# Attention: the scores for the row maxima issued two pairs at a time, every fourth position, in place of one pair every second

**Profile.** One profiled execution on the slowest core, in us unless ns is written; L12 is line 12 of the kernel. 1 busy time (PEld: TensorE's weight loads), 2 busy tenths in 40 slices (PEclk: granted clock), 3 DMA queues, 4 the chain that ended last, 5 costly groups with the idle time before them and its releaser, 6 DMA issues.

```text
span 3620.6 us, 55259 instructions; the slowest of 8 cores (3564.8 to 3620.6 us)
## 1 busy us (share of the span) xinstructions
PE 3172.7 (88%) x15854; PEld 1324.8 (37%) x15854; DVE 1967.3 (54%) x2316; ACT 1981.9 (55%) x3211; POOL 1221.1 (34%) x798
## 2 busy tenths in 40 slices
PE   2446888888898889999998889999999999699999
PEld 2332333333233333333332334444444444244444
DVE  5766767766677677777776614444444444011111
ACT  4753778777788777777776754444444444000000
POOL 4005565665656656666665400000000000011110
PEclk9666999999999999999998999999999999799999
DMA  9874232332333321122125131111112221755554
GB/s 196 186 167 111 77 91 75 87 85 75 84 81 87 91 54 52 51 54 52 51 53 140 29 104 44 44 44 44 45 45 50 50 48 40 198 142 147 149 145 114
DMA packets 438425, 314.91 MB, mean 87 GB/s; under 512 B 361280, under 2 KB 385856, under 8 KB 438144
## 3 DMA queue, kind: packets, MB, share of 16 engines
q0 software_dynamic: 55152, 176.84, 17.8%
q1 hardware_dynamic: 366352, 117.76, 14.2%
q10 hardware_dynamic: 16640, 16.78, 1.5%
HBM read 232.03 MB, written 88.21 MB: 88 GB/s over the span
## 4 chain that ended last, share of the span: by engine, by line
PE 79%; ACT 8%; DMA 5%; issue 4%; DVE 2%; SPq 1%; ACTq 1%; POOL 0%; DVEq 0%; POOLq 0%
PE psF L565 14%; PE psF L542 13%; PE psF L604 12%; PE psF L595 12%; PE psF L636 12%; PE psF L556 8%; ACT arB L917 5%; PE psF L459 2%; DMA arB<-Wo 2%; PE psF L578 2%; PE psF L522 2%; PE psF L626 1%; DMA arC<-x 1%; SPq L386 1%; PE psF L431 1%
## 5 line engine op out<-in xcount | busy, mean ns | idle before, releaser
L754 DVE TENSOR_REDUCE smf<-psF 128x2 f32<-128x1024 f32 x1024 | 1248.9, 1225 | 503.6 <-PE psF L556 474.2
L917 ACT ACTIVATE arB<-psF 128x512 bf16<-128x512 f32 x2048 | 1147.4, 599 | 401.0 <-PE psF L542 381.5
L542 PE MATMUL psF<-arB 128*128 128x512 bf16 (+1 forms) x2048 | 807.7, 394 | 190.9 <-ACT arB L917 176.3
L565 PE MATMUL psF<-arB 128*128 128x512 bf16 x2048 | 783.5, 398 | 0.3 <-ACT arB L917 0.3
L604 PE MATMUL psF<-arB 128*128 128x512 bf16 x2048 | 485.5, 380 | 5.7 <-DMA arB<-wuT_d 5.7
L595 PE MATMUL psF<-arA,arB 128*128 128x512 bf16 x2048 | 484.0, 379 | 0.1
L636 PE MATMUL psF<-arB,arA 128*128 128x512 bf16 x2048 | 451.8, 381 | 29.8 <-DMA arB<-wdT_d 23.7
L795 DVE TENSOR_TENSOR arC<-psF,arC 128x512 f32<-128x512 f32 x256 | 177.0, 692 | 504.0 <-PE psF L604 465.9
L977 ACT ACTIVATE arC<-psF,smf 128x512 f32<-128x512 f32 x256 | 176.3, 689 | 495.9 <-PE psF L595 495.9
L556 PE MATMUL psF<-arB 64*128 64x512 bf16 x2048 | 422.6, 409 | 19.0 <-DVE smf L754 17.3
L542 PEld LDWEIGHTS psF<-arB 128*128 128x128 bf16 (+1 forms) x2048 | 201.8, 99 | 555.6 <-issue 480.5
(11 more groups left out here) (112 smaller groups left out, 2328.2 us busy)
## 6 DMA issues: line engine op xcount, KB each, us to landing
arC<-Wg POOLq DMA_DIRECT2D x64, 512.0 KB, 6.3
arC<-Wu POOLq DMA_DIRECT2D x64, 512.0 KB, 5.3
arC<-Wd POOLq DMA_DIRECT2D x64, 512.0 KB, 4.8
hqT_d<-p1b SPq DMA_DIRECT2D x32, 1024.0 KB, 6.2
arA<-hqT_d SPq DMA_DIRECT2D x32, 1024.0 KB, 9.7
arC<-x SPq DMA_DIRECT2D x32, 512.0 KB, 7.1
arC<-x POOLq DMA_DIRECT2D x32, 512.0 KB, 9.0
y<-arC POOLq DMA_DIRECT2D x32, 512.0 KB, 8.2
```

The costliest lines, as they stand in the source:

```text
L542: pe.matmul(bank(4 + g2 % 2), latE[half][0:rows, kt * 128:(kt + 1) * 128], qe(qb, p, half)[0:rows, :], start=True, stop=True).then_inc(*p_ ...
L565: pe.matmul(bank(6), latV[hu % 2][:, kt, :], pT[(32 * hu + kt) % 8], start=(kt == 0), stop=(kt == 31)).then_inc(*p_pv.up((hu, kt)))
L754: ve.tensor_reduce(mx[n % 2].rearrange("pp (x c) -> pp c x", c=8)[:, c, j * 2: j * 2 + 2], bank((k1 % 2) * 2, 2).rearrange("pp (h k) -> pp ...
L917: ac.activation(pT[g2 % 8], bank(4 + g2 % 2), AF.Exp).then_inc(*a_exp.up(g2))
```

**Old kernel.**

| what | before |
|---|---|
| time, median of 3 runs | 3607.94 us (3607.6 to 3616.03) |
| span of the profiled execution, slowest core | 3620.6 us |
| spans of the 8 cores | 3564.8 to 3620.6 us |
| TensorE matmul busy | 3172.7 us (88%) |
| VectorE busy | 1967.3 us (54%) |
| ScalarE busy | 1981.9 us (55%) |
| GpSimd busy | 1221.1 us (34%) |
| mean granted TensorE clock, slowest core | 0.937 |

**Computes.**

```
xn  = layernorm(x)                                  # x: 8 x 4096 x 1024
q   = xn @ Wq.T        (8 heads of 256)
lat = xn @ Wkv_down.T  (rank 64)
k, v = lat @ Wk_up.T, lat @ Wv_up.T                 # per head
attn = softmax(q k^T / 16) v ; attn = attn @ Wo.T
gate = silu(bitlinear(xn, w_gate)); up = bitlinear(xn, w_up)
ffn  = bitlinear(gate * up, w_down)                 # ternary weights, 8-bit activations
y    = x + attn + ffn
```

**Patch.** Before, at every second position, TensorE waits until VectorE has reduced the pair two back (the one that used the same two banks) and issues one pair. After, at every fourth position, it waits until VectorE has reduced the last pair issued, so that both buffers are free, and issues two pairs one behind the other, each with its own signal. The matmuls, their number, the banks and the reductions are the same; VectorE's program is unchanged.

```diff
--- before.py
+++ after.py
@@ -541,21 +541,21 @@
                     rows = 128 if half else LR + 1
                     pe.matmul(bank(4 + g2 % 2), latE[half][0:rows, kt * 128:(kt + 1) * 128], qe(qb, p, half)[0:rows, :],
                               start=True, stop=True).then_inc(*p_s2.up(g2))
-                if g % 2 == 0 and g < 2048:
-                    k1 = g // 2
-                    n, i = divmod(k1, 32)
-                    j, c = divmod(i, 8)
+                if g % 4 == 0 and g < 2048:
+                    n, i = divmod(g // 2, 32)
+                    j = i // 8
                     qb, p = divmod(n, 4)
-                    b = (k1 % 2) * 2
-                    if k1 >= 2:
-                        pe.wait_ge(*v_max.at(k1 - 2))
+                    if g >= 4:
+                        pe.wait_ge(*v_max.at(g // 2 - 1))
                     if i == 0 and n >= 2:
                         pe.wait_ge(*a_misc.at(("q", n)))
-                    for half in range(2):
-                        r = half * LR
-                        m = pe.matmul(bank(b + half), qe(qb, p, half)[r:r + LR, j * 128:(j + 1) * 128],
-                                      latE[half][r:r + LR, c * 512:(c + 1) * 512], start=True, stop=True)
-                    m.then_inc(*p_s1.up(k1))
+                    for k1 in (g // 2, g // 2 + 1):
+                        c = k1 % 8
+                        for half in range(2):
+                            r = half * LR
+                            m = pe.matmul(bank((k1 % 2) * 2 + half), qe(qb, p, half)[r:r + LR, j * 128:(j + 1) * 128],
+                                          latE[half][r:r + LR, c * 512:(c + 1) * 512], start=True, stop=True)
+                        m.then_inc(*p_s1.up(k1))
                 for e in misc_at.get(g, []):
                     shared(e)
                 for hu, kt in pv_units(g2):
```

**Outcome.** The edit cost 0.89% of the run time.

| what | before | after |
|---|---|---|
| time, median (4 runs each) | 3611.99 us | 3643.3 us (3635.48 to 3662.09) |
| ratio after to before | | 1.0089, 95% interval 1.0058 to 1.012 |
| first to last reduction of L754, median of the 8 cores | 1753.9 us | 1781.3 us |
| granted TensorE clock, 300 to 2000 us, over the 8 cores | 0.93 to 0.94 | 0.94 to 0.96 |

What follows compares the result with a forecast made beforehand. TensorE was taken to limit undisturbed stretches before, the 3.2 us loop after. 256 x 0.45 less 256 x 0.2 is 64 us lost, taken as 45 us after absorption: 3653 us, range 3575 to 3720.

Steps and rivals of the forecast that it cites:

- The pairs now wait for the reduction just ahead, so VectorE stands idle during each hand-over: At the new wait: double buffering is lost; about 0.2 us from VectorE's end to the next pair, 0.50 us to its reduction.
- The loop of two reductions and a hand-over: VectorE and TensorE, per group of four positions: 2.52 us reductions, 0.50 and about 0.2 us hand-over, 3.2 us in all.
- An undisturbed group at 2.6 or 2.8 us before, and about half of the groups disturbed: TensorE before the change: four positions take 2.6 or 2.8 us undisturbed; about half, disturbed, some 4 us; mean 3.45 us.
- The change removes half of the switches, 0.2 us a group: On TensorE: half of the switches between 128-row and 64-row matmuls go, saving 0.2 us per group of four positions.
- The strongest case for the other side: Most groups are disturbed, longer than 3.2 us, and keep 0.2 us each: about 3560 us; chance of faster 0.25.
- 256 undisturbed groups that lose 0.45 us each: Undisturbed half of the 512 groups: each goes from 2.6 or 2.8 us to the 3.2 us loop, 256 x 0.45.
- 256 disturbed ones that gain 0.2 us each: Disturbed half of the 512 groups: longer than the loop, each gains 0.2 us at most from fewer switches.
- some 20 us absorbed: In VectorE's loop: disturbances shorter than 0.6 us hide in the wait; a little absorbed, 64 us taken as 45 us.

**Why the prediction was right, and where its sum was not.**

**The main cause.** The kernel is 0.9% slower (1.0089, 1.0058 to 1.012) because the new wait asks for both buffers of score tiles for the maxima at once. VectorE then has nothing in hand while TensorE makes the next two pairs: 512 times, once a group of four positions (two pairs), at least 0.64 us pass between the end of one reduction and the start of the next, and no group gets under 3.0 us, where the undisturbed ones (those under 3.1 us before) mostly took 2.6 to 2.9 us. Two runs show it. With the pairs issued together but each waiting for the reduction two back, as before, the kernel took 0.9974 of the time before. With the pairs issued apart as before and only the new wait, it took 1.0276. The wait so costs 1.15% (1.0089 over 0.9974, about 41 us) with the pairs together and 2.8% (100 us) with them apart.

**"The pairs now wait for the reduction just ahead, so VectorE stands idle during each hand-over": right.** This was the step that gave the direction.

**The loop of two reductions and a hand-over, put at 3.2 us: 0.2 us too long.** The hand-over was put at 0.50 + 0.2 us and measured 0.49 + 0.15. The two reductions were put at 2.52 us, the time of two neighbours in the kernel before; there the second one still waited for its own pair. Where both pairs lie ready, two take 2.36 us. With the pairs apart and the same wait the two took 2.53 us and the floor was 3.17 us. Such floors are part of the 67 us by which issuing the pairs together relieves the wait (1.0276 to 1.0089): in the stage the two kernels are 74 us apart, and 35 us of it lie in the groups that were undisturbed before the change.

**An undisturbed group at 2.6 or 2.8 us before, and about half of the groups disturbed: right.** Of 511 groups 231 were under 3.1 us before and 265 were at 3.3 us or more, with a mean of 4.07 us.

**"The change removes half of the switches, 0.2 us a group": right for TensorE's own time, but in undisturbed groups nothing of it is kept.** A switch is the passage between 128-row and 64-row matmuls. Before, the steps into a pair and out of it took 0.31 + 0.32 us, 1.26 us for two pairs; two pairs together make 0.31 + 0.54 us, and 0.22 us for the step that has none now, 1.07 us: 0.19 us saved a group. But with the pairs together and each waiting for the reduction two back, as before, an undisturbed group took 2.83 us, more than the 2.6 us that 68 of them had before with all the switches. Laid beside the kernel before group by group, that kernel lost 28 us in the undisturbed groups and gained 38 us in the disturbed ones. The score tiles for the exponentials have two banks, and TensorE can't run ahead of ScalarE by more than these. A round (matmul, hand-over, exponential, hand-over) takes about 1.27 us for two positions (two exponentials of 1.09 us together and 0.18 us of idle time). With a pair at every second position TensorE was busy for 1.29 us in every two positions, and the round was hidden behind it. With the pairs together the two positions that hold the burst take about 1.56 us, and the two others wait for the round: 1.56 + 1.27 = 2.83 us. With both the reductions and the exponentials halved the round was 1.06 us, and the group fell to 2.57 us, while with the pairs apart it stayed at 2.59 us. The strongest case for the other side, about 3560 us through 0.2 us kept by each group, fails twice: the wait binds in the undisturbed groups, and even with the wait taken back the gain was 9 us.

The Trainium skill, on the page "TensorEngine Tiling (Array Packing)", under "Key Properties", says that a change of the tiling mode drains TensorE. This case's trace has a price at that place, which fits: a 64-row pair starts 0.31 us after a 128-row matmul where 128-row neighbours are 0.22 us apart; that the 0.09 us are a drain, no run here shows. The same page of the Trainium skill, under "PSUM Bottleneck", warns that after tiling speeds up the matmuls the copies out of PSUM may set the pace. The groups of 2.83 us, with TensorE waiting for ScalarE to empty a bank, are of that kind, though here it was the grouping of the matmuls that changed and not their tiling.

**Why 45 us was forecast and 32 came.** The forecast took 256 undisturbed groups that lose 0.45 us each (115 us) and 256 disturbed ones that gain 0.2 us each (51 us), less some 20 us absorbed. Each group does the same work in both kernels, so the two traces can be laid side by side, group by group, as a mean over the eight cores. The 234 groups that were under 3.1 us before lose 74 us, 0.31 us each. The 264 that were at 3.3 us or more gain 46 us, 0.18 us each. The rest hardly moves, and the difference is the 27 us of the stage. So the undisturbed loss was the term that was mis-sized: the loop is 3.0 us, and many of these groups had taken 2.8 or 2.9 us. The 20 us for what is absorbed, a term with a reason but without a sum behind it, made up for half of the excess, which was luck.

The gain of the disturbed groups came out near 0.2 us, but only in part from the switches. In 177 of these groups TensorE's granted clock was at the higher level in both kernels, and they gain 18 us, 0.10 us each. The other 87 ran at least partly at the lower level in one of the kernels, and they gain 28 us, 0.33 us each. Part of what the first ones gain is work that now fits into the wait. Eight transposes (L522) do: after the change 55 of the 96 groups with them took 3.0 us, the same as one without, where before they lengthened a pair of positions from 1.29 to 1.74 us. The prediction called that "a little is absorbed". The clock fits the rest: its mean in the stage rose from about 0.935 to 0.95, and the time at the lower level fell from 239 to 183 us (medians of the cores). At the lower of its two levels (1.2 and 2.4 GHz; granted clock 0.50 in this stretch) a pair of positions took 2.37 us before, in place of 1.29:

```profile
1420.71 0.61 PE L556 MATMUL psF<-arB 64*128 64x512 bf16 x2
...
1423.08 0.61 PE L556 MATMUL psF<-arB 64*128 64x512 bf16 x2
```

An estimate from this: 56 us less at the lower level are some 12 groups, 2.1 us cheaper each, or 25 us, near the 28 us above. No run holds the clock fixed, so this division is argued from the traces. Why less time passed at the lower level, and how the 18 us divide between saved switches and absorbed work, stays open.

**What to carry to other kernels.**

When work is batched, look at what the wait in front of the batch asks for: one that needs every buffer at once turns a double buffer into a single one, and the consumer gets nothing to do for a whole hand-over (at least 0.64 us here, 512 times). A wait for each item, on the buffer that it alone needs, keeps the batch without that loss: here the kernel then took 0.9974 of the time before and not 1.0089. And time saved on an engine counts only where that engine has no partner with a fixed round: with two score banks, evenly spread extra work hid the exchange between TensorE and ScalarE, and the same work in one lump did not.

**What the runs showed of the hardware that was not expected.**

Two reductions of 128x1024 out of PSUM take 2.36 us when the second one's input lies ready; single ones are 1.23 us. So the second starts about 0.09 us before the end of the first. Where two took 2.53 us, the second waited for its own pair of matmuls and started 0.07 us after the end of the first. Four 64-row matmuls in a row (two pairs on the two halves of the rows) took 0.54 us to the next 128-row matmul, and two took 0.32 us.

In the stretch from the first to the last reduction TensorE spent 239 us at the lower clock level before the change (median of the cores), 249 us with the reductions halved as well and 256 us with the new wait alone, all three with the pairs apart. With the pairs together it was 183 us after the change, 174 us with the old wait and 186 us with the reductions halved. So the time at the lower level goes with how the pairs are issued; why it does, no run here shows.
